# Row tiles 0 and 1 with a softmax over two column halves, and the rows of the second layer two tiles after the products

**Profile.** One profiled execution on the slowest core, in us unless ns is written; L12 is line 12 of the kernel. 1 busy time (PEld: TensorE's weight loads), 2 busy tenths in 40 slices (PEclk: granted clock), 3 DMA queues, 4 the chain that ended last, 5 costly groups with the idle time before them and its releaser, 6 DMA issues.

```text
span 75.7 us, 1393 instructions; the slowest of 8 cores (74.8 to 75.7 us)
## 1 busy us (share of the span) xinstructions
PE 66.2 (87%) x465; PEld 56.0 (74%) x465; DVE 52.6 (70%) x136; ACT 49.1 (65%) x88; POOL 25.1 (33%) x50
## 2 busy tenths in 40 slices
PE   3994499695999999999999975978999999999960
PEld 1341478364789899999999953436989999999950
DVE  1093686959479599899898603389689999994410
ACT  3332427282999932999918594899999898963000
POOL 1024013315988224999934299300000000000000
PEclk9999999999999999999999999999999999999999
DMA  1899999999999999998100000000000030210431
GB/s 11 288 121 263 300 300 284 329 340 314 329 335 346 340 335 323 327 277 312 50 9 0 0 4 0 0 0 0 0 0 0 9 139 0 79 60 0 142 109 35
DMA packets 4183, 11.56 MB, mean 153 GB/s; under 512 B 464, under 2 KB 976, under 8 KB 4176
## 3 DMA queue, kind: packets, MB, share of 16 engines
q1 hardware_dynamic: 4032, 11.41, 48.1%
q10 hardware_dynamic: 144, 0.07, 0.3%
HBM read 10.42 MB, written 1.05 MB: 151 GB/s over the span
## 4 chain that ended last, share of the span: by engine, by line
PE 56%; ACT 17%; DVE 9%; DMA 8%; issue 6%; SPq 1%; DVEq 0%; ACTq 0%
PE single L754 17%; PE single L663 10%; PE single L664 9%; PE pair L602 9%; DMA wl_raw<-in_front 8%; ACT adj_t_raw L327 4%; PE pair L597 4%; ACT adj_t_raw L370 3%; ACT hT_hi L272 2%; ACT hh L318 2%; DVE stats L393 2%; PE pair L621 2%; PE single L634 2%; DVE hT_lo L414 1%; ACT mj_hi L279 1%
## 5 line engine op out<-in xcount | busy, mean ns | idle before, releaser
L663 PE MATMUL single<-mj_hi,adjT 128*128 128x258 f32 (+1 forms) x64 | 16.2, 292 | 0.1
L754 PE MATMUL single<-hh,adj_t_raw 128*128 128x128 f32 x128 | 15.7, 276 | 0.1
L664 PE MATMUL single<-mj_lo,adjT 128*128 128x256 f32 x64 | 15.6, 281 | 0.0
L754 PEld LDWEIGHTS single<-hh,adj_t_raw 128*128 128x128 f32 x128 | 14.9, 192 | 0.3 <-DVE adj_t_raw L559 0.3
L538 DVE CUSTOM_DVE_ANT_0 adj_t_raw<-adj_t_raw,mask_raw 128x1024 f32<-128x1024 f32 (+1 forms) x9 | 9.9, 1101 | 4.1 <-ACT adj_t_raw L327 4.0
L663 PEld LDWEIGHTS single<-mj_hi,adjT 128*128 128x128 f32 x64 | 12.1, 189 | 0.4 <-DVE mj_lo L425 0.3
L664 PEld LDWEIGHTS single<-mj_lo,adjT 128*128 128x128 f32 x64 | 12.1, 188 | 0.0
L216 POOL TENSOR_SCALAR rstd<-moments 128x1 f32<-128x1 f32 (+1 forms) x12 | 3.4, 281 | 20.8 <-DVE moments L397 20.6
L602 PE MATMUL pair<-ident,adj_t_raw 128*128 128x128 f32 x64 | 8.7, 276 | 0.8 <-ACT adj_t_raw L367 0.4
L327 ACT ACTIVATE adj_t_raw<-n_bc,hh 128x1024 f32<-128x1024 f32 (+1 forms) x9 | 9.0, 1015 | 0.4 <-PE n_bc L686 0.4
L370 ACT ACTIVATE adj_t_raw<-adj_t_raw,neg_max 128x1024 f32<-128x1024 f32 x7 | 8.0, 1145 | 1.4 <-DVE neg_max L538 1.4
(11 more groups left out here) (68 smaller groups left out, 106.0 us busy)
## 6 DMA issues: line engine op xcount, KB each, us to landing
adj_t_raw<-in_adj_t SPq DMA_DIRECT2D x8, 512.0 KB, 13.4
mask_raw<-in_adj SPq DMA_DIRECT2D x8, 512.0 KB, 18.8
out<-xs SPq DMA_DIRECT2D x3, 256.0 KB, 2.4
xs<-in_front SPq DMA_DIRECT2D x2, 256.0 KB, 5.2
wl_raw<-in_front SPq DMA_DIRECT2D x2, 256.0 KB, 4.7
xs<-in_front SPq DMA_DIRECT2D x1, 512.0 KB, 8.0
small<-in_front SPq DMA_DIRECT2D x1, 384.0 KB, 8.5
out<-xs SPq DMA_DIRECT2D x1, 128.0 KB, 2.0
```

The costliest lines, as they stand in the source:

```text
L663: nc.tensor.matmul(bank[:, 0:width], w, mj_hi[:, j, 0:width], start=j == 0, stop=False)
L664: ins = nc.tensor.matmul(bank[:, 0:D], w, mj_lo[:, j, :], start=False, stop=j == T - 1)
L754: ins = nc.tensor.matmul(o_bank[t % O_BANKS][:, 0:H], pT[t % 2][:, j, :], hh[:, j, 0:H], start=j == 0, stop=j == T - 1)
```

**Timings so far.**

| | before |
|---|---|
| time, median of 3 runs | 77.39 us (77.23 to 77.46) |
| the profiled execution: its time, its span | 77.64 us, 75.7 us (core 2) |
| spans of the eight cores | 74.8 to 75.7 us |
| busy PE, PEld, DVE, ACT, POOL | 66.2, 56.0, 52.6, 49.1, 25.1 us |
| 27 to 44 us: busy PE, DVE, ACT | 16.89, 14.74, 11.53 us |
| 44 to 47 us: busy PE, DVE, ACT | 1.97, 0.71, 2.11 us |
| 58 to 72 us: busy PE, DVE, ACT | 14.00, 11.29, 9.16 us |
| chain that ended last: PE, ACT, DVE, DMA | 56%, 17%, 9%, 8% |

**Task.**

```python
h = jnp.maximum(_layernorm(x, axis=-1), 0.0)
# layer 0: deg * (h Wi' + b) + A (h Wj')
x = x + deg[None, :, None] * (mi + b) + jnp.einsum('ij,bjo->bio', a, mj)
h = jnp.maximum(_layernorm(x, axis=-1), 0.0)
# layer 1: attention, 128 wide
h = jnp.einsum('bnf,fo->bno', X, W)
e = leaky_relu(h a0 + swapaxes(h a1), 0.2) + NEG * (1 - adj)
out = jnp.einsum('bij,bjo->bio', softmax(e, -1), h)
x = x + jnp.concatenate([out, h], axis=-1)
```

**Change tried.** Row tiles 0 and 1 now take their softmax over columns 0 to 511 and 512 to 1,023 separately, each half with its own maximum, its own exponent and its own group of four products in one PSUM bank; the halves are weighed by the exponent of the difference of their maximum from the common one, in the addition to the output. The first halves stand between the last tiles of the first layer: `leaky` of both on ScalarE after `hh` of tile 4, their scores on VectorE ahead of `add_neighbours(6)` and `add_neighbours(7)`. `attention_rows` runs two tiles after `neighbours` rather than three, inside it, and `spread_n(0..3)` inside `neighbours(6)`. Two masks change engine, `add_mi` moves, and the matmuls that keep TensorE running fall from 11 to 6. The diff, cut to the orders and the new functions:

```diff
-ACT_MASKS = {4: 0, 6: 1, 7: 2}
-POOL_MASKS = {1: 4, 2: 6, 3: 7, 4: 5}
+ACT_MASKS = {4: 0, 5: 1}
+POOL_MASKS = {1: 4, 2: 6, 3: 7, 4: 5, 7: 2}
 DVE_MASKS = {3: 3}
...
+        def half_bank(t, half):
+            return p_bank[t][:, N // 2:N] if half else agg_bank[t]
...
+            def part_exponent(t, half):
+                scores = row[t][:, halves[half]]
+                act.wait_ge(scores_ready, part_count(t, half))
+                act.activation(scores, scores, ACT.Exp, bias=neg_max_part[:, t, half:half + 1], scale=-1.0,
+                               accum_out=den_half[:, t, half:half + 1]).then_inc(p_ready, 1)
+            def weigh_parts(t):
+                act.wait_ge(lowest_ready, 1)
+                act.activation(part_weight[:, t, :], neg_max_part[:, t, :], ACT.Exp, bias=neg_max[:, t:t + 1],
+                               scale=-1.0).then_inc(weight_ready, 1)
...
+            def part_copy(t, half):
+                act.wait_ge(pt_done, transposed(t, half))
+                act.copy(pT[t % 2][:, T // 2 * half:T // 2 * half + T // 2, :],
+                         half_bank(t, half).rearrange("p (j i) -> p j i", i=P)).then_inc(pT_act, 1)
+            adj_columns(2)
+            adj_columns(3)
+            adj_columns(4)
+            count_neighbours(T - 2)
+            for t in range(2, T):
+                hi2(t - 2)
+                if t == T - 1:
+                    part_exponent(0, 0)
+                if t + 3 < T:
+                    adj_columns(t + 3)
+                hh_copy(t - 2)
                 if t == 2:
-                    for late in range(COUNTED_FROM, T):
-                        count_neighbours(late)
+                    count_neighbours(T - 1)
                 if t in ACT_MASKS:
                     make_mask(ACT_MASKS[t])
+                if t == T - 2:
+                    leaky(0, halves[0])
+                    leaky(1, halves[0])
             hi2(T - 2)
-            hh_copy(T - 3)
-            leaky(0, halves[0])
+            part_exponent(1, 0)
             hh_copy(T - 2)
             hi2(T - 1)
             hh_copy(T - 1)
             leaky(0, halves[1])
-            leaky(1)
+            leaky(1, halves[1])
+            leaky(2)
+            part_exponent(0, 1)
+            part_exponent(1, 1)
+            for t in range(SPLIT):
+                weigh_parts(t)
+            part_copy(1, 1)
...
+            leaky(3)
+            for t in range(SPLIT, T):
                 exponent(t)
-                if t - 1 in ACT_HALVES:
+                if t > SPLIT and t - 1 in ACT_HALVES:
                     copy_pT_half(t - 1)
                 if t < T - 2:
                     leaky(t + 2)
...
+            def part_scores(t, half):
+                dve.wait_ge(leaky_ready, part_count(t, half))
+                mask_ready(t)
                 dve.sem_inc(dve_passed)
-                score_rows(0, halves[half], neg_max_part[:, half:half + 1]).then_inc(part_scores, 1)
+                score_rows(t, halves[half], neg_max_part[:, t, half:half + 1]).then_inc(scores_ready, 1)
...
+            def part_copy(t, half):
+                dve.wait_ge(pt_done, transposed(t, half))
+                dve.tensor_copy(pT[t % 2][:, T // 2 * half:T // 2 * half + T // 2, :],
+                                half_bank(t, half).rearrange("p (j i) -> p j i", i=P)).then_inc(pT_dve, 1)
...
+            def combine():
+                dve.wait_ge(p_ready, part_count(SPLIT - 1, 1))
+                dve.wait_ge(weight_ready, SPLIT)
+                dve.sem_inc(dve_passed)
+                dve.tensor_tensor(part_den[:], den_half[:], part_weight[:], ALU.mult).then_inc(combined, 1)
+                dve.wait_ge(combined, 1)
+                dve.tensor_reduce(den[:, 0:SPLIT], part_den[:], mybir.AxisListType.X, ALU.add).then_inc(combined, 1)
+                dve.wait_ge(combined, 2)
+                dve.reciprocal(rden[:, 0:SPLIT], den[:, 0:SPLIT]).then_inc(combined, 1)
+                dve.wait_ge(combined, 3)
+                for t in range(SPLIT):
+                    dve.tensor_scalar(part_scale[:, t, :], part_weight[:, t, :], rden[:, t:t + 1], None,
+                                      ALU.mult).then_inc(rden_ready, 1)
+            def part_result(t):
+                dve.wait_ge(rden_ready, t + 1)
+                dve.wait_ge(att_done, t + 1)
+                dve.sem_inc(dve_passed)
+                dve.scalar_tensor_tensor(xs[:, t, 0:H], o_bank[t][:, 0:H], part_scale[:, t, 0:1], xs[:, t, 0:H], ALU.mult,
+                                         ALU.add).then_inc(first_half_added, 1)
+                dve.wait_ge(first_half_added, t + 1)
+                dve.scalar_tensor_tensor(xs[:, t, 0:H], o_bank[t][:, H:2 * H], part_scale[:, t, 1:2], xs[:, t, 0:H],
+                                         ALU.mult, ALU.add).then_inc(out_ready, 1)
...
-            first_scores(0)
-            first_scores(1)
-            dve.wait_ge(part_scores, 2)
-            dve.tensor_reduce(neg_max[:, 0:1], neg_max_part[:], mybir.AxisListType.X, ALU.min).then_inc(scores_ready, 1)
-            scores(1)
-            copy_pT(0, slice(0, T // 2))
-            copy_pT(0, slice(T // 2, T))
+            for t in range(COUNTED_FROM):
+                first_layer(t)
+                stats2(t)
+                center2(t)
+                if t in DVE_MASKS:
+                    make_mask(DVE_MASKS[t])
+                if t >= 3 and t - 3 < COUNTED:
+                    add_mi(COUNTED_FROM + t - 3)
+            part_scores(0, 0)
+            add_neighbours(T - 2)
+            stats2(T - 2)
+            center2(T - 2)
+            part_scores(1, 0)
+            add_neighbours(T - 1)
+            stats2(T - 1)
+            center2(T - 1)
+            part_copy(0, 0)
+            part_copy(1, 0)
+            part_scores(0, 1)
+            part_scores(1, 1)
+            dve.wait_ge(scores_ready, part_count(SPLIT - 1, 1))
+            dve.tensor_reduce(neg_max[:, 0:SPLIT], neg_max_part[:], mybir.AxisListType.X, ALU.min).then_inc(lowest_ready, 1)
             scores(2)
-            copy_pT(1)
+            part_copy(0, 1)
+            combine()
             for t in range(3, T):
                 scores(t)
-                result(t - 3)
+                if t - 3 < SPLIT:
+                    part_result(t - 3)
+                else:
+                    result(t - 3)
                 copy_pT(t - 1)
             result(T - 3)
             copy_pT(T - 1)
...
+            def transpose_p(t, half):
+                if t < SPLIT:
+                    pe.wait_ge(p_ready, part_count(t, half))
+                    if half == 0:
+                        pe.wait_ge(x1_ready, T - SPLIT + t + 1)
+                    elif t == 0:
+                        pe.wait_ge(h2_ready, T)
+                    else:
+                        pe.wait_ge(hh_ready, T)
+                elif half == 0:
+                    pe.wait_ge(p_ready, tile_count(t))
...
+            def attend(t, half, js=range(T // 2)):
...
+                cols = slice(H * half, H * half + H) if t < SPLIT else slice(0, H)
+                for q in js:
+                    j = T // 2 * half + q
+                    first = q == 0 if t < SPLIT else j == 0
+                    ...
...
             for t in range(T):
+                neighbours(t, range(2))
                 if t >= 2:
                     transpose2(t - 2)
+                if t == T - 2:
+                    for n in range(T // 2):
+                        spread_n(n)
+                neighbours(t, range(2, 6))
+                if t >= 2:
+                    attention_rows(t - 2)
+                neighbours(t, range(6, T))
             transpose2(T - 2)
+            transpose_p(0, 0)
             attention_rows(T - 2)
             spread_n(T - 4)
             spread_n(T - 3)
+            transpose2(T - 1)
+            transpose_p(1, 0)
             attention_rows(T - 1)
+            attend(0, 0, range(2))
             spread_n(T - 2)
             spread_n(T - 1)
+            attend(0, 0, range(2, T // 2))
+            attend(1, 0)
+            keep_warm(p_bank[0][:, 0:512], 6)
+            transpose_p(0, 1)
+            transpose_p(1, 1)
+            attend(0, 1)
+            attend(1, 1)
+            transpose_p(2, 0)
+            transpose_p(2, 1)
+            for t in range(3, T):
                 for half in range(2):
...
+                    transpose_p(t, half)
+                for half in range(2):
+                    attend(t - 1, half)
+            for half in range(2):
+                attend(T - 1, half)
```

More of the change, by code:

```diff
@@ L20 @@
 ROW_BUFFERS = 4
+SPLIT = 2
 COUNTED = 2
 ROWS_IN = (6, 7, 4, 3, 0, 5, 1, 2)
-ACT_MASKS = {4: 0, 6: 1, 7: 2}
-POOL_MASKS = {1: 4, 2: 6, 3: 7, 4: 5}
+ACT_MASKS = {4: 0, 5: 1}
+POOL_MASKS = {1: 4, 2: 6, 3: 7, 4: 5, 7: 2}
 DVE_MASKS = {3: 3}
@@ L87, in build @@
         neg_max = sb("neg_max", [P, T])
-        neg_max_part = sb("neg_max_part", [P, 2])
+        neg_max_part = sb("neg_max_part", [P, SPLIT, 2])
```

(153 more changed lines are left out.)

**Predicted.** TensorE bounds the first layer and, from tile 3's transposes, the end; between lies a ScalarE and VectorE chain from completed `n_bc`. 77.39 - 0.9 + 1.0 gave about 77.5 us, stated as 77.4 us, between 76.4 and 78.4 us.

**Outcome.** New time over old: 1.0124, so slower.

The changed kernel takes 78.39 us (median of 4 runs, 78.09 to 79.09) against 77.41 us: the ratio is 1.0124, with a 95% interval of 1.0088 to 1.0161. It is slower by about 1.0 us.

A forecast was written before the change was run, and what follows sets the result against it.

The forecast's parts named there:

- The gain behind the completed `n_bc`: From completed `n_bc` to the end: tile 1's products (1.79 us) no longer between transposes of tiles 2 and 3; 0.9 us gained.
- The forecast's list of ScalarE's work ahead of the transposes of tile 3: After completed `n_bc`: two half and two whole `leaky`, exponents and a copy, 9.6 us against 10.1 us before.
- The centred rows of tile 7 later by 2.4 us: End of first layer: one more `attention_rows` and two scorings on VectorE put them near 46.1 us rather than 43.71 us.
- The loss up to `n_bc`: Up to completed `n_bc`: tile 7's later centred rows, less waiting time behind ScalarE that is gone, cost 1.0 us.
- The way to the slower side: Two scorings push tile 7 back 1.5 us and 0.5 us besides, only 0.9 us returns: near 78.5 us; chance of slower 0.38.

**Why the prediction held only at the edge of its range.**

The forecast was 77.4 us, no change that counts, between 76.4 and 78.4 us; 78.39 us lies at its upper edge, so the range held, by 0.01 us and by luck: the change is slower by 1.2% where the forecast time meant no change, and for a reason that the forecast, which had no term for GpSimd, didn't contain. The main cause is that VectorE and GpSimd get in each other's way in the first layer. VectorE's addition of two tensors in SBUF takes 0.42 us alone and up to 1.32 us when one of GpSimd's masks (1.05 us) has begun before it. With four of those masks left out, so that the scores of tiles 4 to 7 go unmasked, all additions took 0.42 to 0.43 us, the stretch from the first product of the first layer to the last VectorE operation fell from 50.98 to 50.22 us on core 0, and the ratio to the kernel before from 1.0124 to 1.0063. The same masks left out of the kernel before changed nothing (0.9991).

The other half of the loss went with a second wait. ScalarE counts the neighbours of tile 6 from a row block of the adjacency, and the new order puts this count ahead of the relu of tile 0. With the masks left out, ScalarE on one core waited 1.28 us for that block, TensorE 0.49 us for the relu, and the last VectorE operation came after 51.00 us in place of 50.22. With the masks left out and the counts of tiles 6 and 7 one tile later the ratio was 1.0002 (0.9977 to 1.0027).

Why the new order runs into it: `transpose2` and `attention_rows` of tile 0 now stand inside `neighbours(2)`, so that VectorE can begin on that sum 7.28 us after the first product of the first layer, in place of 6.59. GpSimd's mask depends on the statistics of the tile before, and starts 1.2 to 2.0 us after the start of their last operation in either kernel. In the kernel before the addition was ahead of the mask by 0.12 to 0.24 us on core 2, three times out of four; in the new one it is behind, three or four times out of four. A small lag is enough: on five cores the additions of tiles 4 and 5 began 0.04 us behind a mask and took 1.27 to 1.29 us. Each stretched addition makes the centred rows late, and these are now wanted earlier, after two of a tile's eight column blocks and not at its end: TensorE waited 0.6 us for tile 4 on core 4. The Trainium skill, page "SBUF — State Buffer", section "Who interferes with whom", says that a VectorE instruction with two SBUF inputs contends with a GpSimd instruction that reads SBUF, and that the order of issue decides who blocks. The traces agree: in the kernel before, the addition with the head start kept 0.42 us and the mask grew to 1.21 us, and the addition that came second ended 0.27 us after the mask.

The steps of the forecast, one by one:

- The gain behind the completed `n_bc`, the column term of the scores, 0.9 us: right. From `hh` of tile 7 to the last VectorE operation it is 25.37 us in place of 26.18, 0.81 us less. The forecast's list of ScalarE's work ahead of the transposes of tile 3 left out one whole `leaky` (there are three, not two); that work still took 9.2 us and not the 9.6 of the forecast (49.23 to 58.42 us on core 4). The transposes of tile 3 come sooner than reckoned, but TensorE, which waits for the exponent before them and again briefly before tile 4 (1.09 and 1.05 us for the transposes in the chain, in place of 0.87), gives 0.4 us of that back.
- The centred rows of tile 7 later by 2.4 us, of which more than half was to come back as waiting time of the old order: right in size without the masks (2.25 us later, 22.70 us on core 0 against 20.45), wrong with them (3.07 us). That the size fits is luck in part, for the terms don't. Of the 2.25 us, 1.7 are work of TensorE that came ahead of the last product (18.78 to 20.47 us): by the order of the two kernels two `attention_rows`, a `transpose2` and four `spread_n`, where the forecast had counted one `attention_rows`, 0.5 us. The other 0.56 us are the scoring ahead of tile 7, where the forecast had two scorings of 0.73 us.
- The loss up to `n_bc`, put at 1.0 us: this is the step that failed, with 1.80 us measured at `hh` of tile 7 (23.87 to 25.67 us). Without the masks it is 0.98 us (24.85 us on core 0). What the forecast lacked in this term are the stretched additions and the waits behind them.
- The way to the slower side was named with its size, 78.5 us, but with another mechanism: the two scorings of the first column halves pushing tile 7 back by their whole 1.5 us. With the scorings put behind the centring the kernel still took 78.67 us against 77.90 (ratio 1.0095), so they aren't the main cause. They do cost something: with the masks left out as well, the three cores that lost nothing by the second wait ended 0.5 us earlier (49.68 against 50.22 us).

The loss adds up from the traces: 1.7 us of TensorE's work brought forward, 0.9 us ahead of the last product that go with the masks (21.37 against 20.47 us), and 0.5 us of scoring make 3.1 us; 1.3 and 0.8 us come back. What is brought forward and what it buys are nearly equal. With the masks left out and ScalarE's two neighbour counts one tile later, the time is that of the kernel before (77.81 against 77.85 us, ratio 1.0002 with an interval of 0.9977 to 1.0027).

Two things stay open. How much of the changed kernel's own 1.0 us is due to the neighbour count ahead of the relu isn't measured, for the counts were not put later with the masks in place. In its profiled execution ScalarE waited 0.59 to 0.91 us for the row block on three cores, and VectorE began on the sum of tile 2 by 0.08 to 0.41 us later there; but the two slowest cores had no such delay, and four stretched additions in place of three. And the masks were left out, not moved; what the change would take with the masks at another place or on another engine wasn't tried.

**What to carry to other kernels.**

A new order on one engine shifts where the operations of two others meet. Before bringing work forward, look in the timeline at what the engine that feeds it does at the same time as its neighbour, above all VectorE and GpSimd on SBUF: an overlap that costs nothing today may hang on a head start of 0.1 or 0.2 us. And when work that used to fill waiting time is moved ahead of the last product of a stage, count all of it as a delay of that stage, and then what the shorter wait gives back.

**What the runs showed of the hardware.**

- Of an addition and a mask that overlap, the one that begins first keeps its time and the other one pays: the addition's record grew from 0.42 to as much as 1.32 us, and ended 0.26 to 0.28 us after the mask in all the overlaps where it came second, on all eight cores. Where the addition came first, by 0.1 to 0.3 us, it kept its 0.42 us and the mask grew from 1.05 to as much as 1.24 us; with the new order of the first layer alone, a lead of 0.02 us was enough, and that mask took 1.31 us. The waiting is inside the record, so that the profile shows a busy engine, not a wait: VectorE's busy time rose from 52.6 to 55.8 us, and 2.1 us of this are the six additions (3.1 us in all before on core 2, 5.2 us after on core 4).
- VectorE's operation before it (L543, one input from SBUF, the other from PSUM) took 0.48 to 0.49 us in the first layer of the changed kernel, whether a mask ran beside it or not.
- The arrival of the same row block of the adjacency differed between cores of one execution by about 0.7 us, counted from each core's own start: with the masks left out, ScalarE waited 0.49 us for it on core 0 and 1.28 us on core 2, both from close to 26.6 us on.
